# A four-layer gated cross-attention kernel: work of the middle layers put in another order on TensorE, ScalarE, GpSimd and VectorE

## What was changed

- TensorE and ScalarE turn and copy base weights 5 to 8 in one run after all four quantised products, not one after each.
- GpSimd waits until the quantised tiles are written, makes the low parts of all nine weights, takes the root of the fourth normalising, adds the bias to `x` (which waits for the fourth normalised tiles), and only then makes the low parts of both latent halves and of the low-rank weights.
- VectorE scales the bias while it waits for the third root, not ahead of the residual; one clip moves from ahead of a residual to the wait for the fifth root.
- ScalarE makes latent half 1 after the fourth turned tiles, the low-rank weights after the exponentials, and takes the magnitude sums as 1, 2 and 3 of them at three places, all ahead of the copies of the low-rank values, where before two stood behind these.

```diff
--- before.py
+++ after.py
@@ -1014,7 +1014,7 @@
                     last = three(pe, PS[:, t, :], [cols(h, c, t) for h in xT],
                                  [h[:, t // QT * NC + c, :] for h in ctxqP], c == 0, c == NC - 1)
                 last.then_inc(y_mm, 1)
-                pe_weights(pe, 3, slice(5 + t, 6 + t))
+            pe_weights(pe, 3, slice(5, 9))
 
         def pe_low_rank(pe):
 
@@ -1449,20 +1449,20 @@
             for t in range(NT):
                 if t + 1 < NT:
                     act_turned(act, NX + NT * 2 + t + 1, xT, (t + 1) * P)
-                act_weights(act, 3, slice(5 + t, 6 + t))
+            act_weights(act, 3, slice(5, 9))
+            act_magnitude(act, 0, 1)
+            act_norm(act, 3)
             act_latents(act, 1)
-            act_low_weights(act)
-            act_norm(act, 3)
             act_small(act, sm1, 137)
             act.wait_ge(act_go, 1)
             act.activation(ge, gl, ACT.Exp).then_inc(act_did, 1)
             act.activation(gsum[:, 4, :], sm1[:, :, 136], ACT.Exp, bias=bthr, scale=-1.0).then_inc(act_did, 1)
-            act_magnitude(act, 0, 2)
+            act_low_weights(act)
+            act_magnitude(act, 1, 3)
             act.wait_ge(hw_tp, 1)
             act.activation(hwT[0], PS[:, BANK_T, :], ACT.Copy).then_inc(hw_hi, 1)
-            act_magnitude(act, 2, 4)
+            act_magnitude(act, 3, 6)
             act_low_values(act)
-            act_magnitude(act, 4, 6)
             act_low_rank(act)
             act_attention(act, A2, None, S2, PT2, 1.0)
             act_weights(act, 5, UP)
@@ -1714,14 +1714,14 @@
             pool_low_context(pool, 0)
             pool_low_context(pool, 1)
             pool_norm(pool, 2)
+            pool.wait_ge(xn_ready, NT * 3)
+            for k in range(9):
+                pool_weight(pool, k)
+            pool_norm(pool, 3)
+            pool_bias(pool)
             pool_latents(pool, 0)
-            for k in range(8):
-                pool_weight(pool, k)
             pool_latents(pool, 1)
-            pool_norm(pool, 3)
             pool_low_weights(pool)
-            pool_weight(pool, 8)
-            pool_bias(pool)
             for t in range(2):
                 pool_low_value(pool, t)
             pool_norm(pool, 4)
@@ -2043,7 +2043,11 @@
             def turned(t):
                 dve_turned(dve, NX + NT * 2 + t, xT, t * P)
 
-            dve_stats(dve, 2, NT)
+            def scale_bias(dve):
+                dve.wait_ge(ld_f1, 96)
+                dve.tensor_scalar(bias1, bias1, gate[:, 5:6], None, ALU.mult).then_inc(biased, 1)
+
+            dve_stats(dve, 2, NT, scale_bias)
             for t in range(NT):
                 v = xn[:, t, :]
                 link(dve, dve.tensor_scalar(v, X[:, t, :], mv[:, t, 0:1], rstd[:, t:t + 1], ALU.subtract, ALU.mult))
@@ -2098,11 +2102,11 @@
             dve_clip(dve, 1, 3)
             dve.wait_ge(hw_hi, 1)
             dve.tensor_tensor(hwT[1], PS[:, BANK_T, :], hwT[0], ALU.subtract).then_inc(hw_lo, 1)
-            for q in range(3):
+            for q in range(2):
                 dve_clip(dve, 0, q)
 
         def dve_low_rank(dve):
-            dve_norm(dve, 4, NT)
+            dve_norm(dve, 4, NT, later=lambda dve: dve_clip(dve, 0, 2))
             dve_clip(dve, 0, 3)
             dve.wait_ge(a2_hi, 5)
             dve.tensor_tensor(cqT[1][0:LQ2], PS[0:LQ2, 0, :], cqT[0][0:LQ2], ALU.subtract).then_inc(a2_lo, 1)
@@ -2237,8 +2241,6 @@
             dve_norm(dve, 1, NT - 1)
             dve_context(dve, 0)
             dve_context(dve, 1)
-            dve.wait_ge(ld_f1, 96)
-            dve.tensor_scalar(bias1, bias1, gate[:, 5:6], None, ALU.mult).then_inc(biased, 1)
             dve_residual(dve, 0, 4, XD[1])
             dve_quantised(dve)
             dve_residual(dve, 1, 1, XD[2], lambda dve: dve_clip(dve, 1, 0))
```

## The computation

```python
# layer 1 "attention": both sides rounded to a grid of 256 levels, then one product
q1 = fake_quant(layernorm(x), x1_scale, x1_zp)     # clip(round(x / s + z), 0, 255), back to float
q2 = fake_quant(ctx, x2_scale, x2_zp)
x = x + tanh(g_xattn[1]) * matmul(q1, q2)
# layer 1 feed-forward: base weights, and 8 experts of rank 16
h = layernorm(x)
base = einsum('bsd,od->bso', h, W_base) + b_base
gate = softmax(h @ W_gate.T); thr = sigmoid(h @ W_thr + b_thr) * 0.125
w = relu(gate - thr) / sum(relu(gate - thr))
x = x + tanh(g_ffn[1]) * (base + 2 * einsum('ner,ne,eor->no', h @ A_w, w, B_w))
# layer 2 attention: low-rank latents; layer 2 feed-forward: ternary weights
C_q = layernorm(x) @ Wq_d; C_kv = ctx @ Wkv_d      # 16 heads on latents of 32
scale = mean(abs(clip(w_up, -1, 1)))               # the "magnitude sums"; the same for w_down
```

## Baseline

| | us |
|---|---|
| time, median of 3 | 1429.86 (1429.4 to 1429.93) |
| the profiled execution: its time, its span | 1427.24, 1425.4 |
| busy: TensorE, VectorE, GpSimd, ScalarE | 1303.2, 1044.3, 725.2, 704.3 |

### Its profile

How to read it: one execution, slowest core, us unless ns; L and a number is a source line. 1 busy time by engine, 2 the same in 40 slices (tenths; PEclk the granted TensorE clock), 3 DMA queues, 4 the chain that set the end, 5 groups by cost and what they waited for, 6 DMA issues and landing times.

```text
span 1425.4 us, 22656 instructions
## 1 busy us (share of the span) xinstructions
PE 1303.2 (91%) x7052; PEld 672.7 (47%) x7052; DVE 1044.3 (73%) x1984; ACT 704.3 (49%) x1715; POOL 725.2 (51%) x742
## 2 busy tenths in 40 slices
PE   6997999999999866888799999979999999999988
PEld 3553444444444334356554454535555445445454
DVE  5556798888989786688866343378887877887864
ACT  4223444454444344687686443455555545555432
POOL 2334676676765555533343331256656665755540
PEclk9999999999999978699999999999999999999999
DMA  7000766756565623000004000055776675675740
GB/s 282 30 30 21 149 136 160 152 136 155 133 161 126 147 108 119 1 1 0 1 1 148 30 30 1 0 117 135 160 168 138 155 175 133 151 171 122 176 100 30
DMA packets 380178, 149.36 MB, mean 105 GB/s; under 512 B 352281, under 2 KB 353945, under 8 KB 379602
## 3 DMA queue, kind: packets, MB, share of 16 engines
q1 hardware_dynamic: 378626, 147.96, 42.9%
q10 hardware_dynamic: 1488, 0.59, 0.2%
HBM read 63.58 MB, written 1.05 MB: 45 GB/s over the span
## 4 chain that ended last, share of the span: by engine, by line
PE 72%; DVE 12%; issue 7%; ACT 4%; POOL 4%; DMA 2%; SPq 0%; DVEq 0%; ACTq 0%; POOLq 0%
PE PS L678 14%; PE PS L679 14%; PE PS L680 14%; PE PS L899 10%; PE PS L914 7%; DVE arena L1963 3%; PE PS L920 3%; DVE arena L1947 2%; PE PS L863 2%; PE PS L731 1%; POOL arena L1584 1%; PE PS L1066 1%; PE PS L851 1%; DMA arena<-x_wv 1%; PE PS L954 1%
## 5 line engine op out<-in xcount | busy, mean ns | idle before, releaser
L678 PE MATMUL PS<-arena 128*128 128x512 f16 (+5 forms) x1164 | 428.5, 370 | 27.4 <-ACT arena L1329 7.9
L679 PE MATMUL PS<-arena 128*128 128x512 f16 (+5 forms) x1164 | 428.8, 370 | 0.0
L680 PE MATMUL PS<-arena 128*128 128x512 f16 (+5 forms) x1164 | 428.0, 369 | 0.0
L1584 POOL TENSOR_SCALAR arena<-arena 128x512 f16<-128x512 f32 (+1 forms) x256 | 279.0, 1090 | 172.6 <-DVE arena L1956 169.4
L1963 DVE SCALAR_TENSOR_TENSOR arena<-arena 128x512 f16<-128x512 f32 (+1 forms) x256 | 272.8, 1066 | 13.8 <-POOL arena L1584 13.0
L1507 POOL TENSOR_TENSOR arena<-arena 128x512 f16<-128x512 f32 (+5 forms) x176 | 213.8, 1226 | 86.2 <-ACT arena L1222 36.6
L1329 ACT ACTIVATE arena<-PS,arena 128x768 f32<-128x768 f32 (+1 forms) x192 | 159.1, 828 | 168.1 <-DVE arena L1947 104.0
L899 PE MATMUL PS<-arena 128*128 128x512 f16 x960 | 237.0, 379 | 2.9 <-DMA arena<-arena 2.9
L1947 DVE TENSOR_REDUCE arena<-PS 128x1 f32<-128x768 f32 (+1 forms) x192 | 165.1, 860 | 46.5 <-PE PS L680 45.6
L678 PEld LDWEIGHTS PS<-arena 128*128 128x128 f16 (+2 forms) x1164 | 116.3, 100 | 160.4 <-issue 27.4
L680 PEld LDWEIGHTS PS<-arena 128*128 128x128 f16 (+2 forms) x1164 | 116.1, 100 | 124.3 <-issue 7.6
(11 more groups left out here) (202 smaller groups left out, 1744.6 us busy)
## 6 DMA issues: line engine op xcount, KB each, us to landing
arena<-x_wq SPq DMA_DIRECT2D x16, 1024.0 KB, 6.1
arena<-x_wo SPq DMA_DIRECT2D x16, 1024.0 KB, 6.3
arena<-arena SPq DMA_TRANSPOSE x256, 3.2
arena<-f_down SPq DMA_DIRECT2D x1, 4096.0 KB, 13.9
arena<-f_up SPq DMA_DIRECT2D x1, 4096.0 KB, 14.0
arena<-ctx SPq DMA_DIRECT2D x2, 1024.0 KB, 12.0
arena<-x_wk SPq DMA_DIRECT2D x2, 1024.0 KB, 9.7
arena<-x_wv SPq DMA_DIRECT2D x2, 1024.0 KB, 14.9
```

The lines of the kernel that those rows point to most:

```text
L678: pe.matmul(ps, lh, rh, start=first, stop=False)
L679: pe.matmul(ps, lh, rl, start=False, stop=False)
L680: return pe.matmul(ps, ll, rh, start=False, stop=last)
L1584: pool.tensor_scalar(m.split[:, h, 0, :], s.prob[:, prob_ring(a, k), :], inv[:, k % 4:k % 4 + 1], 1.0, ALU.mult, ALU.mult).then_inc(s.prob ...
```

## A guess before measuring

The three normalisings of the middle layers, between 516 and 604 us, were taken to bound the kernel, with TensorE idle while VectorE, GpSimd and ScalarE hand tiles on. 10 + 3 - 2 = 11 us off gave 1419.0 us, range 1415 to 1424.

## Measured

Run time went down by 0.53%.

| | before | after |
|---|---|---|
| median of 6 runs, us | 1429.89 (1429.11 to 1430.12) | 1422.81 (1420.45 to 1425.14) |
| ratio | | 0.9947, 95% interval 0.9936 to 0.9959 |
| the profiled execution: its time, its span | 1427.24, 1425.4 | 1422.56, 1420.7 |

By the medians the change makes the kernel 7.1 us faster. The windows of the changed kernel show where TensorE's work moved to: in 516 to 533 it is busy 12.91 us at a granted clock of 0.72, where the kernel before had 8.73 us at 0.51; in 546 to 560 it has 13.38 us where it had 4.06. Columns: window, length, busy us of TensorE, its weight loads, VectorE, ScalarE and GpSimd with the number of instructions, granted clock, DMA share, GB/s.

The account below looks back on a forecast made before the run.

Parts of the forecast that it names:

- Quantised tiles: Ten VectorE steps ahead of the first product, 0.80 us beside GpSimd and 0.43 once it rests: holding GpSimd saves about 4.
- Bias scaling and weight turns: Both are taken from between the residuals and products, which saves about 1 us more.
- The fourth root: Fourth normalising: VectorE idles 3.49 us for the root, behind a latent half in GpSimd's list; little over 1 us saved.
- The stretched tiles: Fourth normalising: four tiles take 5.59 us beside GpSimd's low-rank splits, the fifth's 1.92; holding GpSimd removes 3.7 us.
- The gate: Expert gate: latent and low-rank work beside VectorE's small steps makes a chain with 2.4 us to spare overrun by 2.
- The fifth normalising: With two magnitude sums of ScalarE gone, turned tiles come 2.5 us sooner; the moved clip gives half a us.
- The strongest counter-case of the prediction: VectorE's gate steps and clips are blocked, five of them 3.7 us each: about 1434 us; chance of slower 0.03.

## Review

### Why the prediction was right in its direction and range, and where it missed

The forecast was 1419.0 us, between 1415 and 1424, as a sum of 10 us gained up to the fourth normalising, 3 at the fifth, and 2 lost at the expert gate. Measured were 1422.81, a gain of 7.1 and not 11. In the traces the three terms are 10.5, 0.3 and -3.9 us, together 6.95. The 10 is right in part by luck: two of its four parts missed, in opposite directions. What lies behind the start of the low-rank attention took 821.5 us in the trace of before and 823.9 in that of after; over all the kernels traced it took 820.4 to 824.0, so that difference can't be put down to the change.

The main cause of the measured outcome is GpSimd's order of work. With GpSimd's list alone changed, and TensorE, ScalarE and VectorE left as they were, the kernel took 1421.31 us beside 1428.89 (ratio 0.9934, 0.9913 to 0.9955), by the times as much as the full change; with the weight turns alone moved it took 1427.80 (0.9991, 0.9979 to 1.0003), no gain that can be measured. In the trace of GpSimd's list alone TensorE's turns of the fourth normalising came 10.7 us sooner, where the full change has 10.5; the gain up to the low-rank attention was 4.0 us there and 6.95 with the full change, in an execution with a lower clock behind the gate, so a part from ScalarE's new order is neither shown nor excluded. What GpSimd does to VectorE shows in VectorE's float32 steps on SBUF: many are stretched or stand still while GpSimd works. The four tiles of the fourth normalising took 5.59 us beside GpSimd's low-rank splits and 1.91 without them, and with the splits alone put back behind the fourth root 4.25 us.

The Trainium skill says on "SBUF — State Buffer", under "SBUF: two separate sides", that VectorE and GpSimd share a pair of SBUF ports as an exclusive lock: a GpSimd step, or a VectorE step in a two-port mode or with two SBUF inputs, holds it for the whole instruction, whichever starts first. The traces agree with it as far as they go: a 0.43 us step took 0.80, and the gate step L2096, which has two SBUF inputs and is recorded from 559.83, stood still behind GpSimd's splits, which began at 559.74. That it stood still through three of them, and a tile through four, is what the traces add.

- Quantised tiles, forecast 4 us less: right, 4.19. With GpSimd's wait for the quantised tiles alone taken out again the first product came 2.0 us later; the other half is, by what is left, the latent half that no longer runs there. In time that run (1423.57 us, ratio 0.9947) was level with the full change.
- Bias scaling and weight turns, forecast about 1 more: the bias scaling gave under 0.2, since GpSimd's own work ended only just ahead of the root. The stretch from the first product to the fourth variance became 2.8 us shorter. Three turns of 0.44 us make 1.3 of it. The rest is TensorE's clock: in the kernel before all twelve matmuls of the first product stood 0.43 us apart, at half the full clock, now five of twelve do.
- The fourth root, forecast a little over 1 us of the 3.5: nothing. From variance to root it took 3.74 us before and 3.86 after, since the low parts of the four late weights now stand in GpSimd's list where the latent half stood. They are late because their turns were moved: with GpSimd's list alone changed, and the turns left between the products, the root started 0.25 us behind the variance. There TensorE's turns of the fourth normalising came as early as in the full change (33.19 and 33.36 us), so what the moved turns gave ahead of the variance they took back at the root.
- The stretched tiles, forecast 3.7 less: right, 3.68 from the root to TensorE's first turn. One reading behind it was loose: GpSimd's splits end at 554.89, before the four tiles do (556.56). They held up the first tile, for 4.23 us, and the other three took about 0.45 each.
- The gate, forecast 2 us lost: the mechanism was right, the size was off. VectorE's chain of small steps began 9.6 us sooner and not 10.5, with ScalarE's copies behind the latent half. It took 4.8 us before and 10.1 after, and had 2.4 to spare, so that TensorE waited 3.67 us for the expert weights; 3.9 us were lost. One step alone, blocked through three splits in a row, took 2.84 us and not 0.19. With GpSimd held back until this chain was done, the chain took 4.8 us again.
- The fifth normalising, forecast 3 us gained (2.5 for the sums, half for the moved clip): this is the step that failed, with 0.3 us. From its first tile to the low-rank attention 2.3 us were gained (20.9 to 18.6). But the way from the expert transposes to that tile became 1.9 us longer. Half of this is the clip, which was to give half a us: moved into the wait for the root, it starts at 576.10, and GpSimd's root right behind it takes 1.92 us where it took 1.02. With GpSimd's list alone changed and the clip left where it was, the root took 1.02 again. The other half is the variance's last step, which took 1.11 us beside a split of GpSimd, and 0.17 before; in that same run it took 1.12, so it is not the clip's. The place was taken for idle, but it is idle only for the engine that waits: the other was about to start the very instruction waited for. And of the sums' gain only 0.9 us is theirs: with their later places alone put back the low-rank attention began that much later. ScalarE is done with the low-rank values 13.1 to 13.3 us behind the expert transposes in both kernels, so the later the tiles come, the more of two sums (3.8 us) has passed by then.
- The strongest counter-case of the prediction, five gate steps blocked 3.7 us each and 1434 us: one was blocked that way, for 2.65 us more than before, seven for 0.2 to 0.9 each, and the others not at all.

### What to carry to other kernels

Before work is moved on GpSimd, list what VectorE does in the same us, at the old place and at the new one: here long steps between SBUF tiles took 0.80 us for 0.43, and a chain of 16 small steps 10.1 for 4.8. Price a move by the chain that waits for it: here 10.5 us were gained in two normalisings and 3.9 lost in a chain that had 2.4 to spare. Holding the work back until that chain is done is no remedy if something needs it soon: by the ratios that cost some 4 us here. And a kernel's time is not the sum of its stages alone: the fastest kernel of all (1419.16 us, ratio 0.9919) had the low-rank splits back beside the four tiles, lost 2.6 us there in its trace, had won them back by the fifth normalising, and then ran at a higher clock.

### What the runs showed of the hardware that was not expected

- A VectorE step can stay blocked through several GpSimd instructions in a row: L2096 for 2.84 us, through three splits of 0.96 us each, and in the kernel before the first of the four tiles for 4.23 us (the row below, from the chain that ended last), through four. Elsewhere it got in after one: in the kernel before steps of 0.80 us ran beside GpSimd steps of 0.81 (3.23 us for four), and the gate's other stretched steps took 0.33 to 1.11 us.

```profile
550.97 4.23 DVE arena L1797
```

- Not every VectorE step is stretched. In the gate's chain beside GpSimd the reduces and reciprocals kept their 0.18 to 0.19 us, in the changed kernel as in that with GpSimd's list alone changed, while some of the steps between them, of one and of two input tiles, were stretched. The low parts that VectorE takes from PSUM (L1759) kept their 0.69 us beside GpSimd's bias additions as well.
- It works the other way too: GpSimd's root, a step of 1.00 us, took 1.92 beside a VectorE clip of 1.21, and 1.91 at the fourth normalising of the kernel with GpSimd's list alone changed, beside a clip again.
- TensorE's granted clock can make as much as the change did: with the low-rank splits back behind the root the kernel reached the fifth normalising as late as the changed one, ran the stretch of 584 to 600 us at 0.97 of full speed and not at 0.61, and started the low-rank attention 3.4 us sooner. Why is open.
- The times of the changed kernel spread over 4.7 us (1420.45 to 1425.14), those of the kernel before beside it over 1.0, but beside the experiments over 4.1 and 5.7.
